# Attention scores with each head on its own half of the rows

## The chip, the cores and the metric

The kernel runs on the eight cores of one Trainium2 chip. All cores run the same program, each on its own order of the batches and tokens. The time is that of the slowest core, in device microseconds (us). PE is the matrix engine (PEld its weight loads), DVE the vector engine, ACT the scalar engine, POOL the general one, and SP the queue that starts most DMAs. PE's granted clock is given as a share of 2.4 GHz: 1.00 is 2.4 GHz and 0.50 is 1.2 GHz.

## The reference, cut to what matters

A transformer block: linear attention, a feed-forward block, relative attention, and the feed-forward block again. The feed-forward block holds a softmax attention of its own, with 16 heads of 16 numbers each, and that is what is changed:

```python
q = (src @ Wq).reshape(Bb, Tt, H, DH).transpose(0, 2, 1, 3)
k = (src @ Wk_c @ Wk).reshape(Bb, Tt, H, DH).transpose(0, 2, 1, 3)
v = (src @ Wv_c @ Wv).reshape(Bb, Tt, H, DH).transpose(0, 2, 1, 3)
q, k = _apply_rope(q, sin, cos), _apply_rope(k, sin, cos)
attn = jnp.einsum('bhqd,bhkd->bhqk', q, k) / np.sqrt(DH).astype(np.float32)
attn = jax.nn.softmax(attn, axis=-1)
sa = jnp.einsum('bhqk,bhkd->bhqd', attn, v)
```

There are 4 batches of 1024 tokens (T), C = 256.

## The kernel before

`transformer` runs its stages one behind the other, each with its own buffers and a barrier behind it. `ffn_attend` is called twice: the large attend, `f1`, with 32 units and 1024 queries a unit, and the small attend, `f2`, with 8 units and 512 queries a unit. A unit is two heads of one batch. In names of the trace both are `f_fa`.

q and k arrive as a high and a low part (in `ffn_qk`, four parts), so that products in the engine's reduced float keep their precision. For each unit SP loads (L1024) four stacked blocks of 16 rows, high and low of q against high and low of k, into `qs` and `ks`, both heads side by side in the free dimension. Rows 64 to 95 are zero, and two more rows (96, 97) hold in `qs` the negative maximum of each query as a high and a low part and in `ks` ones. Three buffers of each (`NB`) turn.

A unit has two passes over the scores, each in KT = 8 steps of 128 keys:

- The first pass (F, L1240) multiplies 128 queries with 512 keys of one head over 96 rows into one of three `ring` banks. DVE reduces each bank to its row maximum (L1161). When all are done, PE turns the maxima (L1247), DVE splits their negatives into `nhi` and `nlo` (L1178, L1180), and SP brings these into the two maximum rows of `qs` (L1036, L1039). F runs one unit and LEAD = 3 steps ahead.
- The second pass (S, L1258) multiplies 128 keys with 512 queries over 98 rows, so that the scores come out with the maximum taken off. One `score` tile holds one head of all queries. ACT takes the exponential of each tile into one of four `probs` (L1132).
- The products (P, L1271) multiply `probs` with the values and a column of ones, four blocks of 32 columns (two heads, two halves of the queries) into `acc`. Each block is two instructions, so P is eight a step. Behind the last step ACT copies `acc` to `osb`, PE turns it through a ring bank (L1281), and DVE divides (L1191, L1195).

The order on PE is written out by hand. With four F a step (large attend) it is F, S of head 0, F, S of head 1, F, P of the step before, F; with two F a step (small attend) F, S, S, F, P. `free` lets a writer of a ring bank wait until the bank's reader three places before is through. POOL gathers the values of a unit (`va`, L1090) and fills constant rows (L1080), and beside this POOL and ACT prepare the weights of the next stage.

## Time and profile before

| what | us |
|---|---|
| median of three runs (lowest, highest) | 2406.9 (2398.05, 2413.82) |
| span of the profiled execution, core 3, the slowest | 2403.6 |
| spans of the other cores | 2388.7 to 2399.2 |
| large attend, first pass to the end of its products | about 320 to 1155 |
| small attend | about 2151 to 2286 |

The profile is one execution, and its times are from the start of that execution's span; the span leaves out what lies before the first and behind the last instruction. A matmul's record covers its way through the engine, so that the records of matmuls that follow each other overlap: the distance of the starts tells what each costs. A row of the order of time may hold several instructions (x2, x8); what stands in brackets is the idle time ahead of it and what ended it.

### The profile page before, as it was taken

The numbers are of one execution on the slowest core, as the hardware profiler recorded it, in microseconds if no ns is written. First come the engines' busy times: TensorE is split into PE (matmuls) and PEld (weight loads), VectorE is DVE, ScalarE is ACT, GpSimd is POOL, SyncE is SP. The second block draws the span as 40 slices with busy tenths as digits, with TensorE's granted clock in tenths as the row PEclk, the third lists the DMA queues.
The fourth block names the chain that finished last, engine by engine and source line by source line (L and its number), as shares of the span: only waits on it lengthen the run. The fifth ranks groups of instructions, "written<-read, shape, count | busy, mean of one in ns | idle before, by whom it ended". The sixth has DMA issues, their size and how long they took to land. (4 is left out here: it accounts for less than half of the span.)

```text
span 2403.6 us, 31375 instructions; the slowest of 8 cores (2388.7 to 2403.6 us)
## 1 busy us (share of the span) xinstructions
PE 2096.0 (87%) x11010; PEld 1459.4 (61%) x11010; DVE 1576.1 (66%) x3370; ACT 1012.4 (42%) x1544; POOL 644.4 (27%) x602
## 2 busy tenths in 40 slices
PE   6898769999999999999474899999947999559968
PEld 5787635555555555554262889898945777444446
DVE  5887668888888888886175444444436886457633
ACT  3444416666666666666352222222214332016720
POOL 3456731111100000000045233333336553024310
PEclk9999959999999999999775899999977999768979
DMA  4035963433422422421443110101031000154210
GB/s 118 9 88 151 224 130 60 69 64 72 80 37 48 77 36 42 66 37 19 116 145 126 43 41 21 41 21 40 8 109 48 23 19 9 53 151 106 72 46 9
DMA packets 100272, 160.62 MB, mean 67 GB/s; under 512 B 13492, under 2 KB 67892, under 8 KB 99478
## 3 DMA queue, kind: packets, MB, share of 16 engines
q1 hardware_dynamic: 92150, 131.87, 24.5%
q0 software_dynamic: 7968, 26.75, 3.4%
q8 instruction: 90, 1.47, 0.3%
q14 instruction: 64, 0.52, 0.1%
HBM read 103.98 MB, written 54.01 MB: 66 GB/s over the span
## 5 line engine op out<-in xcount | busy, mean ns | idle before, releaser
L1161 DVE TENSOR_REDUCE f_fa_pm<-f_fa_ring 128x1 f32<-128x512 f32 x1152 | 727.3, 682 | 145.7 <-PE f_fa_ring L1240 143.9
L1132 ACT ACTIVATE f_fa_probs<-f_fa_score 128x1024 f32<-128x1024 f32 (+1 forms) x640 | 566.6, 936 | 391.4 <-PE f_fa_score L1258 391.2
L1240 PE MATMUL f_fa_ring<-f_fa_ks,f_fa_qs 96*128 96x512 f32 x1152 | 482.3, 459 | 47.3 <-DMA f_fa_ks<-ffn_qk 44.4
L1240 PEld LDWEIGHTS f_fa_ring<-f_fa_ks,f_fa_qs 96*128 96x128 f32 x1152 | 210.3, 195 | 340.6 <-DVE f_fa_pm L1161 248.0
L1258 PE MATMUL f_fa_score<-f_fa_qs,f_fa_ks 98*128 98x512 f32 x1152 | 368.3, 402 | 0.5 <-DMA f_fa_qs<-f_fa_nlo 0.4
L1271 PE MATMUL f_fa_acc<-f_fa_probs,f_fa_va 128*32 128x512 f32 (+1 forms) x2560 | 315.6, 565 | 0.9 <-ACT f_fa_probs L1132 0.9
L1258 PEld LDWEIGHTS f_fa_score<-f_fa_qs,f_fa_ks 98*128 98x128 f32 x1152 | 219.5, 192 | 57.4 <-ACT f_fa_probs L1132 12.8
L1090 POOL COPY f_fa_va<-f_fa_values 128x256 f32<-128x256 f32 x40 | 15.7, 395 | 672.7 <-PE f_fa_acc L1271 647.8
L1271 PEld LDWEIGHTS f_fa_acc<-f_fa_probs,f_fa_va 128*32 128x32 f32 x2560 | 50.6, 108 | 116.7 <-issue 92.6
L1887 DVE SCALAR_TENSOR_TENSOR fe_acc<-fe_ex,fe_row,fe_acc 128x256 f32<-128x256 f32 x132 | 63.8, 483 | 86.7 <-PE fe_ex L1962 83.4
L1806 POOL TENSOR_TENSOR fe_hl<-fe_v,fe_hh 128x384 fp32r<-128x384 f32 x88 | 88.7, 1015 | 102.9 <-ACT fe_hh L1845 102.7
L1962 PE MATMUL fe_ex<-f_w_hi,fe_hh 128*128 x264 | 104.9, 397 | 0.0
L1962 PE MATMUL fe_ex<-f_w_lo,fe_hh 128*128 x264 | 102.9, 390 | 0.0
L1962 PE MATMUL fe_ex<-f_w_hi,fe_hl 128*128 x264 | 102.9, 390 | 0.0
L2649 POOL TENSOR_TENSOR ra_prod<-ra_q 128x1024 f32<-128x1024 f32 x32 | 72.7, 2274 | 96.5 <-ACT ra_q L2701 96.5
L1896 DVE SCALAR_TENSOR_TENSOR fe_th<-fe_th,fe_hp 128x384 f32<-128x384 f32 x88 | 48.5, 551 | 72.0 <-ACT fe_th L1863 72.0
L1863 ACT ACTIVATE fe_th<-fe_hp 128x384 f32<-128x384 f32 x88 | 43.3, 492 | 115.8 <-PE fe_hp L1985 115.8
L1858 ACT ACTIVATE fe_sq<-fe_acc 128x256 f32<-128x256 f32 x33 | 13.8, 418 | 174.9 <-DVE fe_acc L1883 174.9
L2701 ACT COPY ra_q<-ra_queries 128x1024 f32<-128x1024 f32 x32 | 32.4, 1012 | 114.6 <-PE ra_queries L2922 114.6
L2824 DVE SCALAR_TENSOR_TENSOR ra_o<-ra_values,ra_sc,ra_o 128x128 f32<-128x128 f32 x192 | 51.7, 341 | 33.8 <-PE ra_values L2922 33.8
L1900 DVE SCALAR_TENSOR_TENSOR fe_v<-fe_th,fe_hp 128x384 f32<-128x384 f32 x88 | 48.8, 554 | 37.0 <-POOL fe_hl L1806 34.3
L2922 PE MATMUL ra_values<-ra_wv_hi,ra_hT_hi 128*128 128x512 f32 x128 | 55.1, 430 | 17.3 <-DVE ra_o L2822 12.8
(444 smaller groups left out, 4272.6 us busy)
## 6 DMA issues: line engine op xcount, KB each, us to landing
f_fa_ks<-ffn_qk SPq DMA_DIRECT2D x160, 128.0 KB
f_fa_qs<-ffn_qk SPq DMA_DIRECT2D x128, 128.0 KB
f_fa_raw<-w POOLq DMA_DIRECT2D x20, 512.0 KB, 4.2
fe_row<-sorted_rows SPq DMA_DIRECT2D x11, 780.0 KB, 4.5
ffn_qk<-fr_hi SPq DMA_DIRECT2D x32, 256.0 KB, 4.3
ffn_qk<-fr_lo SPq DMA_DIRECT2D x32, 256.0 KB, 5.1
f_fa_values<-ffn_values SPq DMA_DIRECT2D x5, 1024.0 KB, 9.2
fr_x<-x SPq DMA_DIRECT2D x8, 512.0 KB, 11.0
```

What stands on the lines that cost most here:

```text
L1132: nc.scalar.activation(probs[(2 * k + h) % 4][:, :], score[h][:, :], ACT.Exp, scale=SCALE).then_inc(exp_done, 1)
L1161: nc.vector.tensor_reduce(pm[:, j // 2 % 2, j // 4, j % 2:j % 2 + 1], bank(x)[:, :], AX.X, ALU.max).then_inc(ring_read, 1)
L1240: nc.tensor.matmul(bank(x)[:, :], qs[u % NB][0:R, h, p * P:(p + 1) * P], ks[u % NB][0:R, h, half * G:(half + 1) * G], start=True, stop=Tru ...
L1258: mm = nc.tensor.matmul(score[h][:, q:q + G], ks[u % NB][:, h, k * P:(k + 1) * P], qs[u % NB][:, h, q:q + G], start=True, stop=True)
L1271: mm = nc.tensor.matmul(acc[32 * s:32 * s + 32, :], va[u % NB][:, k, h, :], probs[(2 * k + h) % 4][:, q * HQ:(q + 1) * HQ], start=k == 0, ...
L1806: nc.gpsimd.tensor_tensor(hl[:, n], v[:, n % 2], hh[:, n].bitcast(F32), ALU.subtract).then_inc(hl_ready, 1)
L1887: link(nc.vector.scalar_tensor_tensor(out=acc[:, k], in0=bank[:, j * C:(j + 1) * C], scalar=row[:, s % SLOTS, k, e:e + 1], in1=acc[:, k], ...
L1900: link(nc.vector.scalar_tensor_tensor(out=v[:, n % 2], in0=th[:, n % 2], scalar=0.5, in1=bank[:, 1, 0:W], op0=ALU.mult, op1=ALU.mult))
L1962: mm = nc.tensor.matmul(out, a[:, c, t], r, start=kc == 0 and j == 0, stop=kc == HID // P - 1 and j == 2)
L2649: nc.gpsimd.tensor_tensor(prod[k][:, :], q[:, j % 2, 0], q[:, j % 2, k], ALU.mult).then_inc(prod_ready, 1)
L2824: ins = nc.vector.scalar_tensor_tensor(out=o[:, f], in0=v_ps[:, f], scalar=p1, in1=o[:, f], op0=ALU.mult, op1=ALU.add)
L2922: mm = nc.tensor.matmul(out, a, r, start=first and n == 0, stop=last and n == 2)
```

## The change

The stack of a unit holds three blocks of 16 rows instead of four (high-high, high-low and low-high; low-low is left out) and has one head on partitions 0 to 47 and the other on 64 to 111, each with its two maximum rows behind it. F contracts over 48 rows and S over 50. The zero rows are gone; the ones are filled over whole blocks of 32 rows ahead of the loads, and the first loads of each buffer wait for this. A score tile holds both heads of 512 queries instead of one head of all, and ACT's exponential goes over such a tile. The two score tiles are used in turn, whatever the head. Each maximum part is brought by two DMAs, one for each head. F goes through the heads in turn, and the order on PE becomes F, F, S, S (one F and one S of each head), once or twice a step, then P.

```diff
@@ -940,28 +940,30 @@
     JT = HQ // P
 
     NB, NV = 3, min(units // 8, 2)
+    QC = query_tokens // G
+    LAG = 4 // QC
 
     FIRSTS = 4 * QT
     PER_STEP, LEAD = FIRSTS // KT, 3
 
-    R = 96
+    R = 3 * DH
     SCALE = 1.0 / DH ** 0.5
     with Phase(nc, tag + "_fa") as ph:
         sb, ps, sem = ph.sb, ph.ps, ph.sem
 
-        qs = [sb(f"qs{i}", [R + 2, 2, query_tokens], F32R) for i in range(NB)]
-        ks = [sb(f"ks{i}", [R + 2, 2, T], F32R) for i in range(NB)]
+        qs = [sb(f"qs{i}", [P, query_tokens], F32R) for i in range(NB)]
+        ks = [sb(f"ks{i}", [P, T], F32R) for i in range(NB)]
 
         V = sb("values", [P, NV, KT, C])
         va = [sb(f"va{i}", [P, KT, 2, 32]) for i in range(NB)]
-        probs = [sb(f"probs{i}", [P, query_tokens]) for i in range(4)]
+        probs = [sb(f"probs{i}", [P, 2, G]) for i in range(4)]
         pm = sb("pm", [P, 2, QT, 2])
         mx = sb("mx", [P, 2 * QT])
         nhi, nlo = sb("nhi", [2 * QT, P], F32R), sb("nlo", [2 * QT, P], F32R)
         osb, ident = sb("osb", [P, HQ]), sb("ident", [P, P])
         rsum = sb("rsum", [P, JT * 4])
         ring = [ps(f"ring{i}", [P, G]) for i in range(3)]
-        score = [ps(f"score{i}", [P, query_tokens]) for i in range(2)]
+        score = [ps(f"score{i}", [P, 2, G]) for i in range(2)]
         acc = ps("acc", [P, HQ])
 
         ident_in, rows_set, va_set = sem("ident_in"), [sem(f"rows_set{i}") for i in range(NB)], sem("va_set")
@@ -1018,12 +1020,14 @@
             def load(u):
 
                 if u >= NB:
-                    sp.wait_ge(score_made, (u - NB + 1) * 2 * KT)
-                for stack, of_product, tokens in ((qs, (0, 0, 1, 1), query_tokens), (ks, (2, 3, 2, 3), T)):
-                    for r, part in enumerate(of_product):
-                        sp.dma_start(stack[u % NB][r * DH:(r + 1) * DH].bitcast(F32),
-                                     qk_d[part, u * 32:(u + 1) * 32, 0:tokens].rearrange("(h d) t -> d h t", h=2)
-                                     ).then_inc(loaded[u % NB], 16)
+                    sp.wait_ge(score_made, (u - NB + 1) * QC * KT)
+                else:
+                    sp.wait_ge(rows_set[u], 2)
+                for h in range(2):
+                    at, rows = 64 * h, slice((2 * u + h) * DH, (2 * u + h + 1) * DH)
+                    for stack, tokens, r, first, last in ((qs, query_tokens, 0, 0, 1), (qs, query_tokens, 1, 0, 2), (ks, T, 0, 2, 4), (ks, T, 2, 2, 3)):
+                        sp.dma_start(stack[u % NB][at + r * DH:at + (r + last - first) * DH].bitcast(F32),
+                                     qk_d[first:last, rows, 0:tokens]).then_inc(loaded[u % NB], 16)
 
             def load_values(b):
                 if b >= NV:
@@ -1033,10 +1037,14 @@
 
             def max_rows(u):
                 sp.wait_ge(nhi_ready, u + 1)
-                sp.dma_start(qs[u % NB][R:R + 1].bitcast(F32), nhi[:, :].bitcast(F32)).then_inc(rows_in[u % NB], 16)
+                for h in range(2):
+                    at = 64 * h + R
+                    sp.dma_start(qs[u % NB][at:at + 1].bitcast(F32), nhi[h * QT:(h + 1) * QT, :].bitcast(F32)).then_inc(rows_in[u % NB], 16)
 
                 sp.wait_ge(ring_read, place["maxima", u] + 1)
-                sp.dma_start(qs[u % NB][R + 1:R + 2].bitcast(F32), nlo[:, :].bitcast(F32)).then_inc(rows_in[u % NB], 16)
+                for h in range(2):
+                    at = 64 * h + R + 1
+                    sp.dma_start(qs[u % NB][at:at + 1].bitcast(F32), nlo[h * QT:(h + 1) * QT, :].bitcast(F32)).then_inc(rows_in[u % NB], 16)
 
             def store(b):
 
@@ -1064,7 +1072,7 @@
 
         def fills(i):
 
-            return [(qs[i][64:R], 0.0), (ks[i][64:R], 0.0), (ks[i][R:R + 2], 1.0)]
+            return [(ks[i][32:64], 1.0), (ks[i][96:128], 1.0)]
 
         @block.gpsimd
         def _(pool):
@@ -1123,13 +1131,14 @@
         @block.scalar
         def _(act):
             def exps(u, k):
-                for h in range(2):
-                    n = u * KT + k
-
-                    act.wait_ge(score_made, 2 * n + h + 1)
-                    if n >= 2:
-                        act.wait_ge(pv_done, n - 1)
-                    nc.scalar.activation(probs[(2 * k + h) % 4][:, :], score[h][:, :], ACT.Exp,
+                for c in range(QC):
+                    step = u * KT + k
+                    n = step * QC + c
+
+                    act.wait_ge(score_made, n + 1)
+                    if step >= LAG:
+                        act.wait_ge(pv_done, step - LAG + 1)
+                    nc.scalar.activation(probs[n % 4][:, :, :], score[n % 2][:, :, :], ACT.Exp,
                                          scale=SCALE).then_inc(exp_done, 1)
 
             def take_result(u):
@@ -1158,7 +1167,7 @@
             def reduce_first(x):
                 _, _, j = x
                 dve.wait_ge(ring_made, place[x] + 1)
-                nc.vector.tensor_reduce(pm[:, j // 2 % 2, j // 4, j % 2:j % 2 + 1], bank(x)[:, :], AX.X,
+                nc.vector.tensor_reduce(pm[:, j % 2, j // 4, j // 2 % 2:j // 2 % 2 + 1], bank(x)[:, :], AX.X,
                                         ALU.max).then_inc(ring_read, 1)
 
             def largest(u):
@@ -1174,7 +1183,7 @@
                 dve.wait_ge(ring_made, place[x] + 1)
                 if u:
 
-                    dve.wait_ge(rows_in[(u - 1) % NB], ((u - 1) // NB + 1) * 32)
+                    dve.wait_ge(rows_in[(u - 1) % NB], ((u - 1) // NB + 1) * 64)
                 nc.vector.tensor_scalar(nhi[:, :], bank(x)[0:2 * QT, 0:P], -1.0, None, ALU.mult).then_inc(nhi_ready, 1)
                 dve.wait_ge(nhi_ready, u + 1)
                 nc.vector.scalar_tensor_tensor(out=nlo[:, :], in0=bank(x)[0:2 * QT, 0:P], scalar=-1.0,
@@ -1230,14 +1239,12 @@
 
             def first_pass(x):
                 _, u, j = x
-                p, h, half = j // 4, j // 2 % 2, j % 2
+                p, half, h = j // 4, j // 2 % 2, j % 2
                 if j == 0:
-                    if u < NB:
-
-                        pe.wait_ge(rows_set[u], 3)
                     pe.wait_ge(loaded[u % NB], (u // NB + 1) * 8 * 16)
                 free(x)
-                nc.tensor.matmul(bank(x)[:, :], qs[u % NB][0:R, h, p * P:(p + 1) * P], ks[u % NB][0:R, h, half * G:(half + 1) * G],
+                rows = slice(64 * h, 64 * h + R)
+                nc.tensor.matmul(bank(x)[:, :], qs[u % NB][rows, p * P:(p + 1) * P], ks[u % NB][rows, half * G:(half + 1) * G],
                                  start=True, stop=True).then_inc(ring_made, 1)
 
             def turn_maxima(u):
@@ -1246,30 +1253,32 @@
                 free(x)
                 nc.tensor.transpose(bank(x)[0:2 * QT, 0:P], mx[:, :], ident[:, :]).then_inc(ring_made, 1)
 
-            def second_pass(u, k, h):
-                n = u * KT + k
-                if k == 0 and h == 0:
-
-                    pe.wait_ge(rows_in[u % NB], (u // NB + 1) * 32)
-                if n:
-
-                    pe.wait_ge(exp_done, 2 * (n - 1) + h + 1)
-                for q in range(0, query_tokens, G):
-                    mm = nc.tensor.matmul(score[h][:, q:q + G], ks[u % NB][:, h, k * P:(k + 1) * P],
-                                          qs[u % NB][:, h, q:q + G], start=True, stop=True)
+            def second_pass(u, k, c):
+                n = (u * KT + k) * QC + c
+                if k == 0 and c == 0:
+
+                    pe.wait_ge(rows_in[u % NB], (u // NB + 1) * 64)
+                if n >= 2:
+
+                    pe.wait_ge(exp_done, n - 1)
+                for h in range(2):
+                    rows = slice(64 * h, 64 * h + R + 2)
+                    mm = nc.tensor.matmul(score[n % 2][:, h, :], ks[u % NB][rows, k * P:(k + 1) * P],
+                                          qs[u % NB][rows, c * G:(c + 1) * G], start=True, stop=True)
                 mm.then_inc(score_made, 1)
 
             def products(u, k):
-                pe.wait_ge(exp_done, (u * KT + k) * 2 + 2)
+                pe.wait_ge(exp_done, (u * KT + k + 1) * QC)
                 if k == 0:
 
                     pe.wait_ge(va_ready, u + 1)
                     if u:
                         pe.wait_ge(osb_ready, u)
                 for s in range(4):
-                    h, q = s // 2, s % 2
+                    h, at = s // 2, s % 2 * HQ
+                    n = (u * KT + k) * QC + at // G
                     mm = nc.tensor.matmul(acc[32 * s:32 * s + 32, :], va[u % NB][:, k, h, :],
-                                          probs[(2 * k + h) % 4][:, q * HQ:(q + 1) * HQ],
+                                          probs[n % 4][:, h, at % G:at % G + HQ],
                                           start=k == 0, stop=k == KT - 1)
                 mm.then_inc(pv_done, 1)
 
@@ -1289,21 +1298,14 @@
             for u in range(units):
                 for k in range(KT):
                     ahead = firsts(u, k)
-                    first, rest = ahead[:PER_STEP // 2], ahead[PER_STEP // 2:]
-                    for x in first[:1]:
-                        first_pass(x)
-                    second_pass(u, k, 0)
-                    for x in first[1:]:
-                        first_pass(x)
-                    second_pass(u, k, 1)
-                    for x in rest[:1]:
-                        first_pass(x)
+                    for c in range(QC):
+                        for x in ahead[2 * c:2 * c + 2]:
+                            first_pass(x)
+                        second_pass(u, k, c)
                     if k:
                         products(u, k - 1)
                     elif u:
                         products(u - 1, KT - 1)
-                    for x in rest[1:]:
-                        first_pass(x)
                     if k == 2 and u:
                         turn_result(u - 1)
                     if k == KT - LEAD and u + 1 < units:
```

## Rows read from the trace of the kernel before

**Rows 1.** Busy time and granted clock by stretch, core 3: stretch, length, PE, PEld, DVE, ACT, POOL, clock, DMA

```profile
341.00:347.00 6.00, 6.00 (x11) 2.87 (x10) 6.00 (x11) 0.00 (x0) 0.00 (x0) 0.50 0.11 24
348.00:352.00 4.00, 4.00 (x11) 3.04 (x10) 3.04 (x6) 2.05 (x2) 0.00 (x0) 0.50 0.00 0
...
400.00:1100.00 700.00, 700.00 (x3649) 358.24 (x3651) 587.70 (x1043) 452.70 (x479) 42.23 (x48) 1.00 0.34 57
...
2170.00:2184.00 14.00, 14.00 (x54) 6.75 (x53) 7.36 (x12) 6.58 (x12) 3.65 (x4) 0.50 0.13 39
2186.00:2200.00 14.00, 14.00 (x101) 6.87 (x100) 12.16 (x24) 10.63 (x19) 6.11 (x5) 1.00 0.57 132
```

**Rows 2.** One step of the large attend in order of time: start, length, engine, line

```profile
701.64 0.73 PE L1240 MATMUL f_fa_ring<-f_fa_ks,f_fa_qs 96*128 96x512 f32 x2
702.17 2.48 DVE L1161 TENSOR_REDUCE f_fa_pm<-f_fa_ring 128x1 f32<-128x512 f32 x4 [0.43 <-PE f_fa_ring L1240]
702.21 0.63 PE L1258 MATMUL f_fa_score<-f_fa_qs,f_fa_ks 98*128 98x512 f32 x2
702.67 0.40 PE L1240 MATMUL f_fa_ring<-f_fa_ks,f_fa_qs 96*128 96x512 f32 x1
...
703.38 0.40 PE L1240 MATMUL f_fa_ring<-f_fa_ks,f_fa_qs 96*128 96x512 f32 x1
703.71 1.07 PE L1271 MATMUL f_fa_acc<-f_fa_probs,f_fa_va 128*32 128x512 f32 x8
704.70 0.73 PE L1240 MATMUL f_fa_ring<-f_fa_ks,f_fa_qs 96*128 96x512 f32 x2
```

**Rows 3.** Turning of the maxima, once a unit, 640 to 1160 us

```profile
L1247 PE MATMUL f_fa_ring<-f_fa_ident,f_fa_mx x20: 274/274/277, 647.5 to 1131.6; 128*16 128x128 f32 x20
```

**Rows 4.** A reduce that PE waits for, large attend, order of time

```profile
366.83 0.69 DVE L1161 TENSOR_REDUCE f_fa_pm<-f_fa_ring 128x1 f32<-128x512 f32 x1 [0.24 <-PE f_fa_ring L1240]
...
367.57 0.19 PEld L1240 LDWEIGHTS f_fa_ring<-f_fa_ks,f_fa_qs 96*128 96x128 f32 x1 [0.40 <-DVE f_fa_pm L1161]
```

**Rows 5.** SP's DMA of a maximum part, small attend, order of time

```profile
2228.75 0.64 SPq L1039 DMA_DIRECT2D f_fa_qs<-f_fa_nlo  x1
```

**Rows 6.** Start of the large attend, order of time

```profile
310.29 1.82 SPq L1024 DMA_DIRECT2D f_fa_qs<-ffn_qk  x4
310.37 1.76 DVE L1156 MEMSET f_fa_qs<- 32x2048 f32 x1 [15.86 <-PEq L58]
...
319.74 19.07 PE L1240 MATMUL f_fa_ring<-f_fa_ks,f_fa_qs 96*128 96x512 f32 x32 [26.66 <-DMA f_fa_ks<-ffn_qk]
320.55 19.21 DVE L1161 TENSOR_REDUCE f_fa_pm<-f_fa_ring 128x1 f32<-128x512 f32 x32 [4.02 <-PE f_fa_ring L1240]
```

**Rows 7.** Start of the small attend, order of time

```profile
2158.81 0.39 POOL L1090 COPY f_fa_va<-f_fa_values 128x256 f32<-128x256 f32 x1 [13.75 <-DMA f_fa_values<-ffn_values]
...
2165.33 4.16 PE L1240 MATMUL f_fa_ring<-f_fa_ks,f_fa_qs 96*128 96x512 f32 x7 [2.91 <-POOL f_fa_ks L1080]
2165.33 0.94 POOL L1080 MEMSET f_fa_qs<- 32x1024 f32 x1
```

**Rows 8.** Core 5, small attend: PE's order of time, and busy time by stretch

```profile
2225.75 0.50 PE L1240 MATMUL f_fa_ring<-f_fa_ks,f_fa_qs 96*128 96x512 f32 x1 [2.20 <-DMA f_fa_ks<-ffn_qk]
...
2226.00:2240.00 14.00, 14.00 (x62) 6.50 (x62) 7.33 (x12) 7.67 (x13) 3.42 (x4) 0.55 0.46 95
```

**Rows 9.** PE in the small attend at the half clock, core 3, order of time

```profile
2177.03 1.05 PE L1258 MATMUL f_fa_score<-f_fa_qs,f_fa_ks 98*128 98x512 f32 x2
2177.88 0.63 PE L1240 MATMUL f_fa_ring<-f_fa_ks,f_fa_qs 96*128 96x512 f32 x1
2178.44 1.08 PE L1271 MATMUL f_fa_acc<-f_fa_probs,f_fa_va 128*32 128x256 f32 x8
2179.45 0.80 PE L1240 MATMUL f_fa_ring<-f_fa_ks,f_fa_qs 96*128 96x512 f32 x1
2180.05 1.05 PE L1258 MATMUL f_fa_score<-f_fa_qs,f_fa_ks 98*128 98x512 f32 x2
```

## The prediction

> **What bounds the kernel now.** I read the stretches with their granted clock first, then the order of time inside one step of attention, then the groups of that line for the length of a unit. Two stages are changed: the large attend (32 units of two heads, 1024 queries, about 340 to 1150 us) and the small one (8 units, 512 queries, about 2150 to 2285 us). In the large one PE is busy in all 700 of 700 us at the full clock while DVE is busy 588 [rows 1]. The reader is to see in the step's order of time that PE is the chain: 701.64 to 704.70 is one step, 3.06 us, and no piece of it waits [rows 2]. It has four first passes (F), four second passes (S) and eight products (P): two F take 0.57 (the first is F3 of the step before), two S 0.46, F and two S 0.71, the last F 0.33 up to P, and P 0.99 up to the next F. DVE reduces the four F's in 2.48 us and then waits 0.43 for PE. A unit is (1131.6 - 647.5)/19 = 25.48 us [rows 3]: eight steps of 3.06 and 1.0 us for the transposes of maxima and result.
>
> **Row pairs.** The change puts the two heads on two halves of the rows, so that two F, or two S, can run side by side. No row of before shows two row halves at work together. The bounds are none (0.23 to 0.24 us for each F or S, as now) and full overlap (0.23 for two). The nearest row is P: eight matmuls of 512 columns on four column tiles start within 0.99 us, 0.12 each, half of what a lone one takes [rows 2]. I take full overlap. PE's own work would then fall from 3.06 to about 0.57 - 0.23 + 3 x 0.23 + 0.10 + 0.99 = 2.1 us.
>
> **But the order changes with it, and the ring has three banks.** The old order was F S S F S S F P F: the fourth F (F3) stood behind P, so that DVE had the time of P to empty its bank. The new one is F F S S F F S S P. F3 writes the bank of F0 of the same step, so it waits for F0's reduce. The new chain, from F0's start: 0.53 to DVE's start (701.64 to 702.17 [rows 2]), 0.69 for the reduce and 0.05 from its end to PE's start (366.83 + 0.69 = 367.52; 367.57 [rows 4]): F3 starts 1.27 us behind F0. From there 0.57 - 0.23 = 0.34 to the S of the same rows, 0.33 to P and 0.99 to the next F0. The sum is 2.93 us against 3.06. So PE gains 0.95 us of its own time and the ring takes 0.82 of it back. A gain of 0.13 x 8 is 1.0 us a unit. Twice a unit a maximum or a result takes a ring bank and puts extra work on DVE ahead of F0's reduce; that lay under PE's work before and is on the chain now, and I give half of the gain back for it. Taken: -0.5 us a unit (bounds 0 and -1.0), x 31 = **-15 us** (0 to -32).
>
> The exponentials stay two ACT instructions of 1024 elements a step, P keeps its eight instructions, and the loads keep eight DMAs a unit with three quarters of the bytes. The large attend covers these, and they cost nothing there. Without that cover: nhi and nlo become four DMAs behind each other on SP instead of two, 2 x 0.64 us more [rows 5]. In the large attend there are two to three steps (6 to 9 us) for them, so nobody waits.
>
> **Start of the two stages.** The fills with 1.0 now lie under the loads, so load(0) waits for two DVE fills of half the size: a fill of 32x2048 is 1.76 us [rows 6], so two of 32x1024 with the gap between are about 2.2. Behind load(0) on SP stand the values, load(1), load(2) and the maximum rows; the first pass is the one that waits for a load (26.66 us idle, ended by DMA [rows 6]). Large attend: **+2**. In the small attend load(1) waits for POOL's fills, and POOL is held up until the values land (its copy is at 2158.81 [rows 7]). Then come two DMA issues and two fills of 0.94 [rows 7], some 3.5 us with the copy, so load(1) starts at about 2163. It needs 9.4 us, as the first load of the large attend (310.29 to 319.74 [rows 6]), or 7.1 by its bytes (half the queries are a quarter of the bytes less). Unit 1's first pass moves from 2165.33 [rows 7] to 2170 to 2172.5: **+6** (5 to 8).
>
> **The clock.** Both stages begin at the half clock. In the large attend PE issues F's at DVE's pace until 347 us, and the clock stays at 0.50; then F and S come back to back, and it is granted in full at 352 [rows 1]. In the small attend it stayed at 0.50 from 2170 to 2184 although PE had no idle time, 54 matmuls in 14 us against 101 in the next 14 [rows 1]. On another core PE waited 2.20 us for a load in the small attend, and the mean over the following 14 us was 0.55 [rows 8]. In the changed kernel PE stands still in every step for F3, at the half clock longer: 0.81 (319.74 to 320.55 [rows 6]) + 0.69 + 0.05 before F3, of which two pairs of 0.43 (two S in a row take 0.85 [rows 9]) are work. So I expect the clock to come back later than now. Large attend: a step at the half clock is 1.55 + 0.60 + 0.56 + twice 0.99 for P = 4.7 us (0.60 and 0.56 from [rows 9]), 1.8 more than 2.93. Six such steps are **+10** (0 if it returns at once; the rival below if it doesn't). Small attend: the half-clock step is 0.60 for the F pair, 0.56 for the S pair up to P and 1.01 for P [rows 9], 2.17 us. Now 59 of 64 steps run at 12 x 14/101 = 1.66 us and five at 3.0, 113 us in all. If the clock stays at half, 64 x 2.17 = 139: **+26** (bounds -5 and +40). The lower end is the full clock: a step of about 1.25, less some 2 us a unit in which the four DMAs of the maximum rows come too late, since three short steps don't cover them. I take the half clock because a wait of that kind is what preceded the fall in rows 8.
>
> **Sum.** -15 + 2 + 6 + 10 + 26 = +29 us on the profiled execution's 2403.6 us span. The median of the runs is 2406.9, 3.3 above that span, so I predict **2436 us**, 1.3% slower. The likeliest case's own range is 2410 to 2460.
>
> **Rivals.**
> 1. *The clock comes back in both stages.* For it: the fall in rows 8 came after a long stop, and the new steps have only short ones. -15 + 2 + 6 + 3 (clock in the large attend) - 5 (small attend at full) = -9: **2398 us**, no change; its fast end is 2375.
> 2. *The large attend stays at the half clock too, in part or in full.* Decided by whether the stall at F3 keeps the clock down the way rows 1 show for 2170 to 2184, where PE was packed even more densely. Each unit would cost 8 x 1.8 = 14 us more: a fifth of the units (six, 84 us in place of the 10) gives about **2510 us**, all of them 2436 - 10 + 14 x 31, some 2860.
> 3. *The step is bound by DVE.* DVE is busy 587.7 of 700 us, 21.4 us in a unit of 25.48 [rows 1]. If the ring's wait weren't last, each unit would shorten by 4.1 us, and the small attend by some 20 us (two reduces, 1.24 us, against 1.66 a step): 2407 - 127 - 20 + 8 + 5 = **2273 us**, faster. Against it: three banks, and F3 behind F0's reduce. The Trainium skill, "TensorEngine Tiling (Array Packing)", Theoretical Speedup, gives up to twice the speed where the contracted dimension is at most 64. By that rule alone the time would be this rival's; no run here shows it yet.
> 4. *The pairs don't overlap.* Then F3's wait of 1.27 us is filled by F, F, S, S, F one behind the other, but its weights are loaded only after the wait, 0.10 us a step, and more where maxima and results come: 0.8 to 1.4 us a unit, +25 to +45, and +8 for the starts: **2450 us**. The change then would not do what it says.
>
> **How the numbers follow.** My forecast 0.30; rival 1 0.25 (0.05 of it under 2383); rival 2 0.22 (0.07 of it over 2720); rival 3 0.10; rival 4 0.13. A measurement of this kernel can tell about 1%, 24 us, from no change. Faster: 0.10 + 0.05 = 0.15. Within 1% (2383 to 2431): 0.20 of rival 1 and 0.07 from the lower edges of my forecast and rival 4, 0.27. Slower: 0.58. The range 2375 to 2720 leaves out rival 3, the fast tail of rival 1 (0.02) and the end of rival 2, 0.19 together; it holds the bounds of the unknown terms.
>
> **What would show it.** In a step of the changed kernel, F0 and F1 (and S, S) start within some hundredths of a us of each other if the pairs overlap, 0.23 apart if not. PE waits for DVE's reduce in front of the second F pair, and F3 starts 1.27 us behind F0. A unit of the large attend is 25.0 us at clock 1.00; 21 would be rival 3, 27 rival 4, 39 rival 2. The first pass starts 2 us later against the fills. The small attend shows a clock near 0.5 and a wait on load(1). The prediction is wrong where a unit is under 24 us, or where the clock of the two stages differs from what I took; the latter is its weakest step.

## The result, and the profile after

The median of the changed kernel is **2478.1 us** against 2406.9; the ratio is 1.0238 [1.0201, 1.0275], slower. The forecast was 2436 in a range of 2375 to 2720. In some executions of these kernels the cores of a die are granted a lower clock and take longer; the medians count these, the ratios and the times of runs 3, 4 and 6 leave them out.

The profiled execution of the changed kernel took 2496.7 us on core 3 and 2425 to 2469 on the others, and its cores differ much in the large attend. So lengths of whole stages are given as a range over the eight cores, and those of the large attend also from run 6 below, which only fills two buffers earlier.

| stage | before | after |
|---|---|---|
| first pass starts, core 3, us | 319.74 | 327.97 |
| one unit of the large attend, core 3, us | 25.48 | 24.83 |
| large attend, first pass to last product, us | 836 to 839 | 826 to 875 (run 6: 832 to 851) |
| of it at the half clock, us | 31 to 38 | 60 to 199 (run 6: 82 to 136) |
| small attend, us | 127 to 135 | 166 to 172 |
| of it at the half clock, us | 19 to 37 | 102 to 141 |

The half clock is summed from the granted clock in each core's trace; core 3, whose rows follow, has the most of it in the large attend. The unit is read off the turning of the maxima, as in [rows 3]; after, core 3, (1156.3 - 709.4)/18 = 24.83:

```profile
L1254 PE MATMUL f_fa_ring<-f_fa_ident,f_fa_mx x19: 277/277/278, 709.4 to 1156.3; 128*16 128x128 f32 x19
```

A step of the large attend in order of time, core 3 (start, length, engine, line), answers to [rows 2]:

```profile
801.73 1.06 PE L1280 MATMUL f_fa_acc<-f_fa_probs,f_fa_va 128*32 128x512 f32 x8
...
802.73 0.50 PE L1247 MATMUL f_fa_ring<-f_fa_ks,f_fa_qs 48*128 48x512 f32 x2
...
803.07 0.39 PE L1266 MATMUL f_fa_score<-f_fa_qs,f_fa_ks 50*128 50x512 f32 x2
...
803.27 1.89 DVE L1170 TENSOR_REDUCE f_fa_pm<-f_fa_ring 128x1 f32<-128x512 f32 x3 [0.46 <-PE f_fa_ring L1247]
803.30 0.39 PE L1247 MATMUL f_fa_ring<-f_fa_ks,f_fa_qs 48*128 48x512 f32 x1
...
804.01 0.50 PE L1247 MATMUL f_fa_ring<-f_fa_ks,f_fa_qs 48*128 48x512 f32 x1 [0.32 <-DVE f_fa_pm L1170]
804.01 0.73 PE L1266 MATMUL f_fa_score<-f_fa_qs,f_fa_ks 50*128 50x512 f32 x2
804.68 0.64 PE L1280 MATMUL f_fa_acc<-f_fa_probs,f_fa_va 128*32 128x512 f32 x4
```

The reader is to see two things. Two matmuls on two row halves take the time of one: "x2" lasts 0.50 for F and 0.39 for S, as a single F does (0.39, 0.50). And the fourth F starts at 804.01, 1.28 us behind the first, when DVE's reduce has emptied its bank. From P to P it is 2.95 us.

Busy time and granted clock by stretch, core 3 (stretch, length, PE, PEld, DVE, ACT, POOL, clock, DMA share, GB/s), against [rows 1]:

```profile
350.00:500.00 150.00, 145.59 (x495) 51.11 (x499) 85.99 (x151) 65.89 (x67) 12.83 (x11) 0.50 0.11 35
...
600.00:1100.00 500.00, 448.36 (x2676) 161.28 (x2679) 427.93 (x766) 345.00 (x347) 22.43 (x30) 1.00 0.16 48
2190.00:2250.00 60.00, 30.37 (x114) 12.02 (x116) 26.84 (x46) 9.95 (x10) 13.66 (x19) 0.50 0.25 75
2250.00:2300.00 50.00, 39.83 (x260) 13.90 (x258) 30.04 (x58) 27.01 (x29) 15.82 (x13) 0.72 0.35 98
```

At the full clock PE is busy 448 of 500 us, where it was busy all the time before. In the small attend it stands still for a fifth of the time even between 2250 and 2300, and the clock is at its lower level (0.50, 1.2 GHz) or between the two in the mean. What it waits for is in the starts of both stages in order of time, core 3, which answer to [rows 6, 7]:

```profile
311.45 1.10 SPq L1029 DMA_DIRECT2D f_fa_qs<-ffn_qk  x2
...
327.97 1.19 PE L1247 MATMUL f_fa_ring<-f_fa_ks,f_fa_qs 48*128 48x512 f32 x3 [33.94 <-DMA f_fa_ks<-ffn_qk]
...
2193.43 1.08 SPq L1029 DMA_DIRECT2D f_fa_qs<-ffn_qk  x2
...
2206.29 1.19 PE L1247 MATMUL f_fa_ring<-f_fa_ks,f_fa_qs 48*128 48x512 f32 x3 [24.96 <-DMA f_fa_ks<-ffn_qk]
...
2224.54 1.22 PE L1247 MATMUL f_fa_ring<-f_fa_ks,f_fa_qs 48*128 48x512 f32 x3 [7.16 <-DMA f_fa_ks<-ffn_qk]
```

From the first issue of load(0) to the first pass it is 327.97 - 311.45 = 16.5 us; before it was 319.74 - 310.29 = 9.45 [rows 6], with a third more bytes. Over all cores it is 16.0 to 17.8 us here and was 8.6 to 10.6. In the small attend it is 12.9 us on core 3 and was 2151.32 - 2143.76 = 7.6 in the kernel before:

```profile
2143.76 2.06 SPq L1024 DMA_DIRECT2D f_fa_qs<-ffn_qk  x4
...
2151.32 9.51 PE L1240 MATMUL f_fa_ring<-f_fa_ks,f_fa_qs 96*128 96x512 f32 x16 [16.93 <-DMA f_fa_ks<-ffn_qk]
```

Unit 1 waits another 7.16 us. The waits of PE around the small attend, core 3, 2170 to 2320 (total, times, longest; the longest lies ahead of the first pass):

```profile
PE f_fa_ring L1247 <- DMA f_fa_ks<-ffn_qk: 42.7, 5, 25.0
```

The large attend waits for a load too, once or twice on a core. The waits in mid-stage, at the full clock, were 1.3 to 2.0 us on five cores, and the clock fell with each of them, for 3 to 44 us; on two others they were 0.36 and 0.56 us, and it stayed at 1.00. Core 1 in order of time, and its stretches:

```profile
615.47 0.50 PE L1247 MATMUL f_fa_ring<-f_fa_ks,f_fa_qs 48*128 48x512 f32 x2 [1.91 <-DMA f_fa_ks<-ffn_qk]
```

```profile
600.00:610.00 10.00, 8.91 (x56) 3.23 (x52) 8.43 (x17) 7.80 (x9) 3.32 (x3) 1.00 0.36 83
...
617.00:630.00 13.00, 13.00 (x48) 4.23 (x48) 7.18 (x14) 5.40 (x6) 0.00 (x0) 0.50 0.04 7
630.00:644.00 14.00, 14.00 (x52) 4.58 (x49) 7.37 (x13) 7.67 (x8) 3.31 (x3) 0.50 0.23 78
```

### The profile page after: what moved, and what is told of

It reads as the page before. It is cut to its first block and busy times, and to the rows that moved or that the text cites. A ratio compares the mean times of both kernels' runs of the same rounds, so it can differ in the third digit from the quotient of the medians.

```text
span 2496.7 us, 31321 instructions; the slowest of 8 cores (2425.1 to 2496.7 us)
## 1 busy us (share of the span) xinstructions
PE 2079.4 (83%) x11010; PEld 1322.5 (53%) x11010; DVE 1560.7 (63%) x3368; ACT 1034.5 (41%) x1480; POOL 631.5 (25%) x598
## 5 line engine op out<-in xcount | busy, mean ns | idle before, releaser
L1170 DVE TENSOR_REDUCE f_fa_pm<-f_fa_ring 128x1 f32<-128x512 f32 x1152 | 715.1, 682 | 215.6 <-PE f_fa_ring L1247 214.4
L1141 ACT ACTIVATE f_fa_probs<-f_fa_score 128x1024 f32<-128x1024 f32 x576 | 588.3, 1025 | 461.5 <-PE f_fa_score L1266 459.7
L1247 PE MATMUL f_fa_ring<-f_fa_ks,f_fa_qs 48*128 48x512 f32 x1152 | 449.3, 547 | 157.3 <-DMA f_fa_ks<-ffn_qk 89.3
L1247 PEld LDWEIGHTS f_fa_ring<-f_fa_ks,f_fa_qs 48*128 48x128 f32 x1152 | 181.1, 209 | 534.0 <-DVE f_fa_pm L1170 316.0
L1280 PE MATMUL f_fa_acc<-f_fa_probs,f_fa_va 128*32 128x512 f32 (+1 forms) x2560 | 361.5, 642 | 1.5 <-ACT f_fa_probs L1141 0.9
L1266 PE MATMUL f_fa_score<-f_fa_qs,f_fa_ks 50*128 50x512 f32 x1152 | 349.8, 468 | 10.6 <-DMA f_fa_qs<-f_fa_nlo 9.2
L1266 PEld LDWEIGHTS f_fa_score<-f_fa_qs,f_fa_ks 50*128 50x128 f32 x1152 | 153.4, 212 | 29.0 <-DMA f_fa_qs<-f_fa_nlo 12.0
L1118 POOL TENSOR_TENSOR f_w_lo<-f_fa_raw,f_w_hi 128x1024 fp32r<-128x1024 f32 x20 | 47.3, 2364 | 85.9 <-ACT f_w_hi L1159 85.9
```

Of the source, the lines that this page charges most:

```text
L1141: nc.scalar.activation(probs[n % 4][:, :, :], score[n % 2][:, :, :], ACT.Exp, scale=SCALE).then_inc(exp_done, 1)
L1170: nc.vector.tensor_reduce(pm[:, j % 2, j // 4, j // 2 % 2:j // 2 % 2 + 1], bank(x)[:, :], AX.X, ALU.max).then_inc(ring_read, 1)
L1247: nc.tensor.matmul(bank(x)[:, :], qs[u % NB][rows, p * P:(p + 1) * P], ks[u % NB][rows, half * G:(half + 1) * G], start=True, stop=True).t ...
L1266: mm = nc.tensor.matmul(score[n % 2][:, h, :], ks[u % NB][rows, k * P:(k + 1) * P], qs[u % NB][rows, c * G:(c + 1) * G], start=True, stop= ...
L1280: mm = nc.tensor.matmul(acc[32 * s:32 * s + 32, :], va[u % NB][:, k, h, :], probs[n % 4][:, h, at % G:at % G + HQ], start=k == 0, stop=k = ...
```

## The experiments

**1. The new rows in the old order.** The small attend then has F, S pair, F, P.

```
-                    for c in range(QC):
-                        for x in ahead[2 * c:2 * c + 2]:
-                            first_pass(x)
-                        second_pass(u, k, c)
+                    first, rest = ahead[:PER_STEP // 2], ahead[PER_STEP // 2:]
+                    for x in first[:1]:
+                        first_pass(x)
+                    second_pass(u, k, 0)
+                    for x in first[1:]:
+                        first_pass(x)
+                    for c in range(1, QC):
+                        second_pass(u, k, c)
+                    for x in rest[:1]:
+                        first_pass(x)
                     if k:
                         products(u, k - 1)
...
+                    for x in rest[1:]:
+                        first_pass(x)
```

> The layout of the change is kept (heads on two row halves, score tile of both heads), the order of a step is the old one: F, S pair, F, S pair, F, P, F. Ring theory (the pairs overlap, and the second F pair's wait for DVE ate the gain): F's are single again and cost 0.24 each, the S pairs still save 0.46 a step, no step waits for the ring; a unit of the large attend at clock 1.00 takes about 23.2 us against 24.7 after and 25.4 before, and if the clock behaves as in the changed kernel the time is about 2430. Rival (the paired matmuls cost more than their start times show, in weight loads or in drains between row sizes): the unit stays at 24.5 to 25.5, and the time at 2470 or above. Clock theory: PE waits less than in the changed kernel but has fewer rows at work than before; clock in the large attend between the two.

Measured: 2415.3 us, ratio 0.9961 [0.993, 0.9993]. A unit is (1075.7 - 658.1)/18 = 23.20 us on core 3:

```profile
L1254 PE MATMUL f_fa_ring<-f_fa_ident,f_fa_mx x19: 276/276/277, 658.1 to 1075.7; 128*16 128x128 f32 x19
```

The pairs do give time, 2.3 us a unit, once F hardly waits for a reduce. The small attend stayed at 163 to 172 us.

**2. The old rows in the new order.**

```
-                    for x in first[:1]:
+                    for x in ahead[:2]:
                         first_pass(x)
                     second_pass(u, k, 0)
-                    for x in first[1:]:
+                    for x in ahead[2:]:
                         first_pass(x)
                     second_pass(u, k, 1)
-                    for x in rest[:1]:
-                        first_pass(x)
```

> The kernel before (96 and 98 rows, one head at a time), with only the order of the change: F, F, S S, F, F, S S, P. Ring theory: F3 waits for F0's reduce, 1.27 us behind F0, which the five matmuls between nearly fill; a weight load of 0.10 is laid bare a step, and P no longer covers DVE: a unit of 26.0 to 26.9 us at clock 1.00 against 25.4, the time about 2430 to 2455. Rival (the order costs nothing, the loss is all in the layout): unit 25.4, time 2407. Clock theory: no matmul has fewer rows than before, so the clock comes back as before (about 30 us of half clock in the large attend, 20 to 40 in the small one).

Measured: 2443.5 us, one run; a unit is (1142.7 - 661.5)/18 = 26.73 us on core 3, and the clock is as before (32 to 35 us at the half clock in the large attend, small attend 129 to 133 us):

```profile
L1247 PE MATMUL f_fa_ring<-f_fa_ident,f_fa_mx x19: 277/278/278, 661.5 to 1142.7; 128*16 128x128 f32 x19
```

So the order alone costs 1.25 us a unit, the rows alone save 2.3, and both together save 0.65: the order costs 1.6 with the new rows. The shorter matmuls leave more of the reduce uncovered: PE is idle for 0.32 us ahead of F3 in the step of the change above, and hardly ever in this run.

**3. Both S pairs ahead of the second F pair.**

```
-                    for c in range(QC):
-                        for x in ahead[2 * c:2 * c + 2]:
-                            first_pass(x)
-                        second_pass(u, k, c)
+                    for x in ahead[:2]:
+                        first_pass(x)
+                    for c in range(QC):
+                        second_pass(u, k, c)
+                    for x in ahead[2:]:
+                        first_pass(x)
```

> The changed kernel with one move: in the large attend both S pairs stand ahead of the second F pair (F F, S S, S S, F F, P). The small attend has the changed kernel's order anyway. Ring theory: the second S pair now lies inside the wait of 1.27 us, so a step is 1.27 + 0.33 + 0.99 = 2.6 us and a unit 22 to 23.2 us at clock 1.00; with the changed kernel's clock the time is about 2420 to 2435. Rival (PE's own cost of the pairs): the unit stays at 24.5 or above. Clock theory: PE does the same work in less time, so the clock of the large attend isn't lower than in the changed kernel; the small attend stays at 165 to 175 us.

Measured: 2397.5 and 2400.3 us (before in the same session 2410 to 2428; too few for an interval). A step in order of time, core 3:

```profile
801.67 0.49 PE L1247 MATMUL f_fa_ring<-f_fa_ks,f_fa_qs 48*128 48x512 f32 x2
...
802.01 0.64 PE L1266 MATMUL f_fa_score<-f_fa_qs,f_fa_ks 50*128 50x512 f32 x4
802.20 2.49 DVE L1170 TENSOR_REDUCE f_fa_pm<-f_fa_ring 128x1 f32<-128x512 f32 x4 [0.21 <-PE f_fa_ring L1247]
...
802.48 0.97 PE L1247 MATMUL f_fa_ring<-f_fa_ks,f_fa_qs 48*128 48x512 f32 x2
802.95 0.18 PEld L1247 LDWEIGHTS f_fa_ring<-f_fa_ks,f_fa_qs 48*128 48x128 f32 x1 [0.51 <-DVE f_fa_pm L1170]
...
803.38 1.06 PE L1280 MATMUL f_fa_acc<-f_fa_probs,f_fa_va 128*32 128x512 f32 x8
...
804.37 0.50 PE L1247 MATMUL f_fa_ring<-f_fa_ks,f_fa_qs 48*128 48x512 f32 x2
```

F3 still waits 1.28 us behind F0 (its weights at 802.95), but four S now lie in that time. The step is 2.70 us, and DVE waits only 0.21 of it. The unit is 22.94 us ((1070.7 - 657.7)/18, core 3). The small attend stayed at 165 to 171.

**4. Matmuls that nobody reads, to bring the clock up early.** They are added to the computation; nothing is left out.

```
+            for _ in range(40):
+                nc.tensor.transpose(score[0][:, 0, 0:P], ident[:, :], ident[:, :])
             for x in before:
...
+                nc.tensor.matmul(score[0][:, 0, :], ks[0][:, 0:P], ks[0][:, 0:G], start=True, stop=True)
```

> The changed kernel with matmuls added in both attends whose result nobody reads: 40 transposes of the identity while PE waits for the first load, and one matmul of 128 rows and 512 columns behind each first pass ahead of unit 0 (into a score bank that the first S overwrites). The steps of the units are unchanged. Theory that the late clock at the start is the loss: the clock is at 1.00 when unit 0 begins and holds; half clock in the large attend falls from 60 to 199 us to under 40 on every core, the small attend falls from 170 to 125 to 135 us, the time is 2395 to 2420. Rival (the steps of the change can't hold the clock, however it begins): the small attend falls back to half clock within its first units and stays above 150 us, and the time is 2450 or more.

Measured: 2506.4 us, one run, worse than the change. It didn't put the question as meant. Stretches of core 3, and two first passes with one added matmul between them in order of time:

```profile
310.00:320.00 10.00, 6.22 (x40) 5.99 (x40) 1.82 (x2) 0.00 (x0) 1.67 (x6) 0.72 0.35 61
320.00:328.00 8.00, 0.00 (x0) 0.00 (x0) 0.00 (x0) 0.00 (x0) 0.00 (x0) 0.66 0.71 179
330.00:370.00 40.00, 40.00 (x56) 15.80 (x56) 19.01 (x28) 0.00 (x0) 6.21 (x9) 0.50 0.25 74
```

```profile
329.78 0.79 PE L1247 MATMUL f_fa_ring<-f_fa_ks,f_fa_qs 48*128 48x512 f32 x1 [11.30 <-DMA f_fa_ks<-ffn_qk]
330.50 0.80 PE L1300 MATMUL f_fa_score<-f_fa_ks 128*128 128x512 f32 x1
331.23 0.79 PE L1247 MATMUL f_fa_ring<-f_fa_ks,f_fa_qs 48*128 48x512 f32 x1
```

The transposes did bring the clock up, and the wait for the load took it away again. Then a 48-row and a 128-row matmul in turn took 0.72 us each instead of 0.43 (two S in a row took 0.85 [rows 9]): the weight load, 0.29 us, isn't hidden behind the matmul ahead of it. The first passes of unit 0 then ran at 1.45 us instead of DVE's 0.60 and took 26 us longer. What a warm start would be worth stays open.

**5. More rows in each matmul.** The added rows hold zeros in `qs` against ones in `ks`.

```
-    R = 3 * DH
+    R = 62
...
-            return [(ks[i][32:64], 1.0), (ks[i][96:128], 1.0)]
+            return [(ks[i][32:64], 1.0), (ks[i][96:128], 1.0), (qs[i][32:64], 0.0), (qs[i][96:128], 0.0)]
```

> The changed kernel with more rows in each matmul and nothing else in the steps: the maximum rows lie at 62 and 63 of a half instead of 48 and 49, rows 48 to 61 hold zeros against ones, F contracts over 62 rows and S over 64. Instructions, order, columns and ring are the same, so a unit at clock 1.00 stays at 24.7 us; two more fills a buffer put the small attend's load(1) about 2 us later. Theory that the clock doesn't return because a pair of 48-row tiles leaves a quarter of the rows idle: the half clock of the large attend falls from 60 to 199 us to under 50 on every core, the small attend from 166 to 172 down to 130 to 145 us, the time to about 2400 to 2425. Rival (the stop at F3 and the drains between passes keep the clock down, whatever the rows): clocks and lengths as in the changed kernel, the time 2460 to 2490.

Measured: 2453.3 us, ratio 1.0156 [1.0114, 1.0198]. This was the run that told most. In the large attend the half clock fell to 42 to 50 us on every core (820 to 828 us long), at the same unit of 24.83 us ((1056.7 - 659.4)/16): more rows at work bring the clock back sooner. In the small attend it fell to 66 to 97 us, but the stage was no shorter, 166 to 171. Something else set its end, and on core 4 it is plain, in order of time and in its stretch:

```profile
2236.14 0.79 PE L1247 MATMUL f_fa_ring<-f_fa_ks,f_fa_qs 62*128 62x512 f32 x2 [6.34 <-DMA f_fa_ks<-ffn_qk]
```

```profile
2230.00:2250.00 20.00, 13.26 (x99) 4.92 (x99) 11.48 (x23) 10.20 (x12) 6.25 (x5) 0.83 0.29 83
```

PE stands still for about 7 us in every unit for a load (34.2 us in five waits between 2190 and 2300). SP issued that load's eight DMAs from 2221.63 to 2226.4, and the first pass could start at 2236.14, 14.5 us behind the first issue.

**6. The fills of buffers 1 and 2 ahead of the values.**

```
+            for i in range(1, NB):
+                set_rows(i)
             values(0)
...
-            for i in range(1, NB):
-                set_rows(i)
```

> The changed kernel, with GpSimd's fills for buffers 1 and 2 moved ahead of its wait for the values, so that load(1) and load(2) aren't held up behind the values. If my term for the small start holds (load(1) late by 5 to 8 us): unit 0 to unit 1 of the small attend takes 19 to 22 us instead of 26 to 29, and the small attend 160 to 166 us. If the loads are late for their own transfer (9 us each behind the values on one queue), the first unit stays at 26 to 29. The large attend is the same in both.

Measured: 2464.6 us, one run. Unit 0 to unit 1 of the small attend takes 22.8 to 25.1 us instead of 26.5 to 29.3, the stage 163 to 169. So the fills held load(1) for about 4 us; the rest is the transfer.

**7. Two forms: the large attend as in 3, the small one as before the change.**

```
-        ffn_attend(nc, "f2", qk_d, v_d, heads_d, w, parts, 8, T // 2)
+        ffn_attend_rows(nc, "f2", qk_d, v_d, heads_d, w, parts, 8, T // 2)
```

> Two forms in one kernel: the large attend on row halves with both S pairs ahead of the second F pair, the small attend as it was before the change (96 and 98 rows, one head at a time). Theory (the loss of the small attend is the clock that the half-row steps can't bring back): the small attend returns to 127 to 135 us, with the half clock for 20 to 40 us of it, the large one is 768 to 782 us; the time is 2397 - 37 = 2360, ratio to before 0.975 to 0.985. Rival (the small attend loses its clock because of what runs ahead of it, the shorter large attend or the later start, and not because of its own steps): it stays above 150 us, and the time at 2385 or more.

Measured: 2355.1 us, ratio 0.9756 [0.9721, 0.979]; small attend 128 to 137 us. What runs ahead of the small attend isn't the cause. But the old form brings its loads with it, so this run doesn't tell the clock from the loads.

**8. Edits 3, 5 and 6 together.** No new edit.

> Both attends on row halves with 62 and 64 rows, both S pairs ahead of the second F pair, and GpSimd's fills ahead of the values. If more rows bring the clock back: large attend 750 to 770 us, small attend 115 to 135 us, the time 2340 to 2360. If they don't: 775 and 160 to 165 us, the time 2385 to 2400.

Measured: 2392.0 us, ratio 0.991 [0.9877, 0.9943]; large attend 765 to 777, small 160 to 167. The small attend is where it was.

**9. The loads by row.** A load of two parts takes its source as 16 rows of two parts. The producers store k's two parts in the other order, so that the three products stay the same.

```
-                    for stack, tokens, r, first, last in ((qs, query_tokens, 0, 0, 1), (qs, query_tokens, 1, 0, 2), (ks, T, 0, 2, 4), (ks, T, 2, 2, 3)):
-                        sp.dma_start(stack[u % NB][at + r * DH:at + (r + last - first) * DH].bitcast(F32),
-                                     qk_d[first:last, rows, 0:tokens]).then_inc(loaded[u % NB], 16)
+                    for stack, tokens, first in ((qs, query_tokens, 0), (ks, T, 2)):
+                        sp.dma_start(stack[u % NB][at:at + 2 * DH].bitcast(F32),
+                                     qk_d[first:first + 2, rows, 0:tokens].rearrange("a r t -> r a t")).then_inc(loaded[u % NB], 16)
+                        sp.dma_start(stack[u % NB][at + 2 * DH:at + 3 * DH].bitcast(F32),
+                                     qk_d[first // 2 * 3, rows, 0:tokens]).then_inc(loaded[u % NB], 16)
...
-                        dst = rows[2 * kind + part].rearrange("(h o i) t -> o h i t", o=2, i=DH // 2)[odd]
+                        dst = rows[2 * kind + (part ^ kind)].rearrange("(h o i) t -> o h i t", o=2, i=DH // 2)[odd]
```

> The changed kernel with the same eight loads a unit and the same bytes, laid out otherwise: a load of two parts takes row by row (16 rows of two parts) instead of part by part (two parts of 16 rows), so the slowest dimension of its source is 16 and no longer 2; the producers store k's two parts in the other order so that the products stay the same three. New theory (the small attend is bound by its loads: in the run with 62 and 64 rows PE waited 34.2 us in five waits for them between 2190 and 2300, on one core, and a load took 11 to 14 us from its first issue against 8.3 before, although it has fewer bytes): a load lands within 6 to 9 us, the first pass no longer waits, the small attend's units fall from 17.5 to 21.5 to 12 to 15 us and the stage from 166 to 172 to 115 to 140 us; the first pass of the large attend starts 3 to 8 us earlier; the time is 2420 to 2450. Theory of the prediction (the short steps' stop keeps the clock at one half, the loads don't matter): the small attend stays at 160 or more, the time at 2460 to 2490.

Measured: 2424.2 us, ratio 1.0066 [1.0038, 1.0095]. The small attend takes 129 to 142 us. The start of the large attend in order of time, core 3:

```profile
312.85 0.61 SPq L1029 DMA_DIRECT2D f_fa_qs<-ffn_qk  x1
...
321.41 1.19 PE L1249 MATMUL f_fa_ring<-f_fa_ks,f_fa_qs 48*128 48x512 f32 x3 [24.25 <-DMA f_fa_ks<-ffn_qk]
```

The same eight DMAs with the same bytes land in 8.6 us instead of 16.5 (7.1 to 8.6 over the cores). Between 344 and 1080 us no core waits for a load any more, and in the small attend the units that run at the full clock take 12.4 to 13.5 us. Two cores keep the half clock for two to three units there (18.2 to 18.4 us each) before it comes back. The half clock of the stage fell with the waits, to 44 to 95 us from 102 to 141.

The Trainium skill, "DMA: Bandwidth & Descriptors", Why a DMA increments its semaphore by 16 and not by 1, states that a DMA is spread over as many engines, up to 16, as divide the slowest dimension above 1 of both its ends. By that rule a source of two parts with 16 rows each goes over 2 engines, and 16 rows with two parts each over 16. The landing times here agree with it. So do the small packets of one unit's time, core 3, before (730 to 755.48), after and in this run (730 to 754.83):

```profile
DMA packets 450, 1.09 MB, mean 43 GB/s; under 512 B 160, under 2 KB 192, under 8 KB 448
DMA packets 330, 0.83 MB, mean 33 GB/s; under 512 B 104, under 2 KB 136, under 8 KB 328
DMA packets 385, 0.82 MB, mean 33 GB/s; under 512 B 160, under 2 KB 192, under 8 KB 384
```

The change has 56 packets under 512 B fewer in a unit, 14 for each of its four loads of two parts, and run 9 has them back. That is what one small packet for each engine that takes part would give, with 2 engines instead of 16. The trace doesn't name the engine that carried a packet.

**10. Everything: edits 3, 5, 6 and 9.**

> The loads by row together with 62 and 64 rows, both S pairs ahead of the second F pair, and GpSimd's fills ahead of the values. Load theory: large attend 750 to 770 us, small attend 110 to 130, the time 2340 to 2355, below the kernel with two forms (2355) or level with it. If the small attend's loss isn't the loads: 160 to 166 us there and a time of 2385 to 2395, as without the new loads.

Measured: **2325.3 us, ratio 0.9621 [0.9603, 0.9638]**. Large attend 755 to 757 us, small 116 to 121, alike on all cores. Stretches of core 4:

```profile
400.00:1050.00 650.00, 626.79 (x3774) 249.72 (x3767) 602.60 (x1078) 464.35 (x493) 41.75 (x47) 1.00 0.19 50
2100.00:2190.00 90.00, 81.38 (x665) 30.84 (x657) 68.55 (x137) 68.29 (x74) 36.02 (x27) 0.95 0.35 98
```

DVE is now busy 603 of 650 us in the large attend, where it was 588 of 700 before [rows 1], so little is left there before DVE would bound the step.

**11. As 10, with 48 and 50 rows.** The edit of 5 taken back.

> The kernel of all four edits (2325 us) with 48 and 50 rows again in place of 62 and 64; loads by row, the order and the early fills stay. Theory that idle rows alone hold the clock back at the start of a stage: the large attend has 55 to 80 us at half clock instead of 34 to 37 and takes 765 to 775 instead of 755 us, the small one 120 to 135 instead of 116 to 121, the time 2335 to 2350. Rival (once no load is waited for, the rows don't matter): 755 and 118 us, the time 2320 to 2328.

Measured: 2350.7 us, ratio 0.971 [0.9651, 0.977]. In the large attend the rows make no difference (755 to 758 us, 35 to 41 at the half clock): with the S-first order and the loads by row the clock comes back without them. In the small one they do: 126 to 132 us on seven cores, with 51 to 70 at the half clock against 20 to 33 in run 10. On core 2 the clock never came back, 156 us, although PE stood still for 1.7 of 140 us and waited for no load. Core 2 here, and in run 10:

```profile
2080.00:2220.00 140.00, 138.32 (x731) 45.81 (x730) 84.31 (x161) 76.13 (x80) 38.92 (x29) 0.50 0.27 72
...
2080.00:2190.00 110.00, 99.44 (x767) 38.84 (x766) 85.59 (x168) 77.28 (x83) 40.88 (x33) 0.93 0.37 97
```

**12. As 10, with one DMA for both heads' maximum rows of a kind.**

```
-                for h in range(2):
-                    at = 64 * h + R
-                    sp.dma_start(qs[u % NB][at:at + 1].bitcast(F32), nhi[h * QT:(h + 1) * QT, :].bitcast(F32)).then_inc(rows_in[u % NB], 16)
+                sp.dma_start(qs[u % NB][R::64].bitcast(F32), nhi[:, :].bitcast(F32)).then_inc(rows_in[u % NB], 16)
...
+                sp.dma_start(qs[u % NB][R + 1::64].bitcast(F32), nlo[:, :].bitcast(F32)).then_inc(rows_in[u % NB], 16)
```

> The kernel of all four edits with one DMA for both heads' high parts of the maxima and one for both low parts, two a unit instead of four. In that kernel PE waited 6.3 us in seven waits for the low parts in the small attend (one core). If the four issues in a row on SP (0.6 us each) make them late: that wait goes, a unit of the small attend falls from 12.9 to 12.2 us, and the time by 4 to 7 us to about 2319. Rival (a DMA whose slowest dimension is 2 is carried by two engines, so it lands no earlier): the wait stays, and the time at 2325 or a few us above.

Measured: 2320.7 us, ratio 0.9609 [0.9569, 0.9648]. The wait for the low parts is gone (on core 0 it was 6.3 us in seven waits in run 10), so the four issues in a row had made them late. A unit takes about 12.1 us and the stage 110 to 115. By the whole time it can't be told from run 10, whose interval lies inside this one's.

## Why the prediction was right or wrong

The sign and the range held; the size was half (+29 us forecast, about +57 by the ratio), and one cause, the loads, was missed.

- **Row pairs overlap, the ring takes the gain back: right.** F3 was forecast 1.27 us behind F0 and is 1.28 behind; the step 2.93, measured 2.95. The unit gained 0.65 us instead of 0.5, -20 us over 31 units instead of -15. Runs 1 to 3 show that it is the order that lays the wait bare: 23.20 and 22.94 us a unit where it is covered. No run has a fourth bank.
- **Rival 3 (DVE is the bound): wrong for this change.** The doubling in the Trainium skill, "TensorEngine Tiling (Array Packing)", Theoretical Speedup, is there for the pair itself, 0.50 us for two F, and didn't reach the step, 2.95 for 3.06. Run 10 comes near that rival, with DVE busy for 93% of the large attend. Rival 4 fell with the first pair.
- **"the loads keep eight DMAs a unit with three quarters of the bytes. The large attend covers these, and they cost nothing there": this step failed.** The working took a load's time from its bytes (9.4, or 7.1), and overlooked that the diff turns the source of half the loads from 16 rows into two parts. A load took 16.5 us instead of 9.45. Hence the start of the large attend: +2 forecast, +9 on core 3 from the issue of `ident`, the first DMA of the stage. The fills are 2.0 of it, as forecast, and the load 7.1. The start of the small attend, for which the sum has no term, is later by 7 in the same way (2.0 and 5.3). Hence also the waits of up to 2.0 us in mid-stage.
- **Small attend, "If the clock stays at half, 64 x 2.17 = 139: +26", with +6 for load(1): the sum was near (+32, measured some +38), and that is luck.** The half clock came as forecast, and its step of 2.17 us was priced rightly: core 2 of run 11, with no load to wait for, needs 18.2 us a unit (eight steps and the transposes) and 156 us for the stage. But the late loads alone allow no more: in run 5 a unit takes 19 to 21 us although half of the stage has the full clock. The two limits lie close together and do not add up. Run 9 takes the loads' delay away and gives back about 35 us, and in these the clock's return is contained, as the half clock fell to 44 to 95 us with the same steps and rows. So the loads are the main cause here: short stops and few rows alone kept the clock down for two to three units on two cores of run 9, and for the whole stage on one of run 11. The wait of 2.20 us for a load in [rows 8] was read as a fact about the clock; it also showed that the small attend had almost no time to spare for its loads. The late maximum rows, priced at 2 us a unit at the full clock, cost 0.9 in run 10.
- **"Six such steps are +10", the clock of the large attend: mis-sized.** 82 to 136 us at the half clock in run 6 (60 to 199 in the change's own profile) against 31 to 38 before. The stage of run 6 is 4 us shorter to 15 longer than 836 in spite of the -20, so the clock costs some +16 to +35. In run 9, without any load to wait for, 77 to 131 us remain; 42 to 50 with more rows (run 5); 47 to 66 in the S-first order (run 3), 35 to 41 in that order with the loads by row (run 11). So it is the stop at F3 together with idle rows, as taking away either of them brings the clock back sooner, and the waits for loads are the smaller part.

With the measured terms, taking the middle of each range, -20 + 9 + 26 + 7 + 38 = +60: the units, the start of the large attend, its clock, the start of the small attend and its length. The ranges are wide enough for the +57.

## What to carry to other kernels

When a change halves an engine's work, look for the buffer that the freed time was covering: here three PSUM banks, and an order that puts the fourth write of a step behind the first one's reader. When a diff reshapes a load, read its slowest dimension before its bytes; the same bytes in the same eight DMAs took 16.5 or 8.6 us. And when a stage sits at a low clock, ask first what it waits for: a run that raised the clock without making the stage shorter was what found the loads.

## What the runs showed of the hardware

- Two matmuls of 48 rows on the two row halves start within 0.01 us of each other and take 0.50 us together, as one does.
- With 48-row and 128-row matmuls in turn the weight load (0.29 us) is laid bare: 0.72 us apiece at the clock of 0.50 (run 4), where S behind S costs 0.43 [rows 9].
- A wait of 1.91 us for a load came ahead of 27 us at the half clock; waits of 0.36 and 0.56 us left the clock at 1.00. PE that was busy for 138 of 140 us with half-row matmuls stayed at 0.50 for the whole stage; with 62 and 64 rows in the same instructions the same core had 0.93 over the stage (runs 11 and 10). On the seven other cores of run 11 the clock came back after 51 to 70 us.
- The same 768 KB in eight DMAs landed in 16.5 us with a source of two parts of 16 rows in half of them, with 104 packets under 512 B in a unit, and in 8.6 us with 16 rows of two parts, with 160.
